# Two layers of a conditioned transformer on one core: the first MLP's activation by ScalarE's Silu in one step

**Profile.** How to read it: one execution, slowest core, us unless ns; L and a number is a source line. 1 busy time by engine, 2 the same in 40 slices (tenths; PEclk the granted TensorE clock), 3 DMA queues, 4 the chain that set the end, 5 groups by cost and what they waited for, 6 DMA issues and landing times.

```text
span 200.4 us, 5562 instructions
## 1 busy us (share of the span) xinstructions
PE 163.5 (82%) x2176; PEld 126.5 (63%) x2176; DVE 138.8 (69%) x382; ACT 85.6 (43%) x195; POOL 121.2 (60%) x215
## 2 busy tenths in 40 slices
PE   7597966979797969999999999996788388555792
PEld 2373645847655946896897789686487247343582
DVE  6601327267879988989989998898979865753301
ACT  3134171543653356665575665655254143230000
POOL 4310102028699699959959967994994979580100
PEclk9759699999999999999999999999999757996558
DMA  5961465999980000000000000000000000000000
GB/s 152 226 212 25 137 181 170 248 264 232 228 179 3 3 3 3 2 0 18 3 0 18 3 0 5 20 0 5 15 0 3 6 9 2 3 12 3 15 0 15
DMA packets 8476, 12.15 MB, mean 61 GB/s; under 512 B 1538, under 2 KB 7170, under 8 KB 8450
## 3 DMA queue, kind: packets, MB, share of 16 engines
q1 hardware_dynamic: 8196, 11.73, 23.5%
q10 hardware_dynamic: 254, 0.07, 0.1%
HBM read 10.98 MB, written 0.81 MB: 59 GB/s over the span
## 4 chain that ended last, share of the span: by engine, by line
PE 58%; POOL 16%; DVE 14%; ACT 5%; issue 5%; DVEq 0%; POOLq 0%; ACTq 0%
POOL pa L246 11%; PE bank_f L986 8%; PE bank_a L914 7%; PE bank_b L986 6%; PE bank_e L1012 5%; PE bank_f L1003 4%; PE bank_f L1024 4%; PE bank_e L1003 2%; PE bank_e L986 2%; DVE s L673 2%; POOL rstd L367 2%; POOL pq L238 2%; PE bank_s L898 2%; ACT xmT L445 2%; PE bank_c L986 2%
## 5 line engine op out<-in xcount | busy, mean ns | idle before, releaser
L246 POOL TENSOR_TENSOR pa<-P,QKV 128x288 f32<-128x288 f32 x64 | 48.8, 791 | 1.5 <-ACT P L503 1.5
L238 POOL TENSOR_TENSOR pq<-QKV 128x288 f32<-128x288 f32 x64 | 46.3, 761 | 2.1 <-ACT QKV L499 2.1
L365 POOL TENSOR_TENSOR ve<-mv,epst 128x1 f32<-128x1 f32 x32 | 6.4, 201 | 58.8 <-DVE mv L604 58.8
L697 DVE TENSOR_REDUCE bank_d<-pa 128x36 f32<-128x576 f32 x32 | 24.0, 749 | 5.0 <-POOL pa L246 5.0
L673 DVE TENSOR_REDUCE s<-pq 128x64 f32<-128x576 f32 x32 | 22.7, 740 | 3.6 <-POOL pq L238 3.4
L367 POOL TENSOR_TENSOR rstd<-ve,mhalf 128x1 f32<-128x1 f32 x32 | 18.0, 561 | 2.5
L1024 PE MATMUL bank_f<-wp,y 32*32 32x144 f32 (+1 forms) x320 | 12.6, 303 | 5.7 <-DVE y L714 4.9
L613 DVE SCALAR_TENSOR_TENSOR bank_d<-X,mv,MOD 128x144 f32<-128x144 f32 x32 | 12.1, 394 | 7.5 <-ACT MOD L437 6.3
L986 PE MATMUL bank_f<-xmT,w1m 128*128 128x128 f32 x64 | 14.7, 317 | 1.8 <-ACT xmT L445 1.1
L914 PE MATMUL bank_a<-xmT,attn 128*100 128x128 f32 x64 | 14.7, 315 | 1.0 <-ACT xmT L445 1.0
L1003 PE MATMUL bank_f<-w,hT 128*128 128x144 f32 (+1 forms) x80 | 13.2, 317 | 2.7 <-DVE X L635 1.7
(11 more groups left out here) (128 smaller groups left out, 373.9 us busy)
## 6 DMA issues: line engine op xcount, KB each, us to landing
MOD<-kept SPq DMA_DIRECT2D x16, 216.0 KB, 5.5
MOD<-kept SPq DMA_DIRECT2D x16, 108.0 KB, 3.4
MOD<-kept SPq DMA_DIRECT2D x24, 54.0 KB, 3.3
wa<-in_wa SPq DMA_DIRECT2D x4, 270.0 KB, 5.7
w<-in_dn SPq DMA_DIRECT2D x2, 360.0 KB, 7.6
w1m<-in_up SPq DMA_DIRECT2D x2, 288.0 KB, 6.8
out<-X SPq DMA_DIRECT2D x8, 72.0 KB, 1.6
X<-in_x SPq DMA_DIRECT2D x1, 432.0 KB, 7.2
```

The costliest lines, as they stand in the source:

```text
L238: return engine.tensor_tensor(pq[:, hs], q.unsqueeze(2).broadcast_to([P, n, H, HD]), k.unsqueeze(1).broadcast_to([P, n, H, HD]), ALU.mult)
L246: return engine.tensor_tensor(pa[:, hs], p.unsqueeze(2).broadcast_to([P, n, HD, H]), v.unsqueeze(1).broadcast_to([P, n, HD, H]), ALU.mult)
L697: nc.vector.tensor_reduce(o1[:, hs], pa[:, hs], axis=AX.X, op=ALU.add).then_inc(S["dve_o1"], 1)
```

**Old kernel.**

| | before |
|---|---|
| median of 3 runs | 203.54 us |
| profiled execution, its own time | 202.16 us |
| its span in the profile | 200.4 us |
| PE busy | 163.5 us (82%) |
| DVE busy | 138.8 us (69%) |
| POOL busy | 121.2 us (60%) |
| ACT busy | 85.6 us (43%) |
| chain that ended last | PE 58%, POOL 16%, DVE 14%, ACT 5%, issue 5% |
| ACT's table loads, 1.283 us each | 14 |

**Reference program.**

```python
# block 0 (causal attention within a sequence, silu MLP)
mod = silu(c) @ Wa + ba;  sh_msa, sc_msa, g_msa, sh_mlp, sc_mlp, g_mlp = split(mod, 6)
x = x + g_msa * attn(ln(x) * (1 + sc_msa) + sh_msa)
x = x + g_mlp * (silu(modulated_ln(x) @ W1 + b1) @ W2 + b2)      # W1: 144 x 576
# block 1 (attention over the heads of each row, gelu MLP)
x = x + gate_msa * heads_attention(modulated_ln(x))
x = x + gate_mlp * (gelu(modulated_ln(x) @ fc1_w + fc1_b) @ fc2_w + fc2_b)
```

**Modification.** Silu takes the place of Tanh on ACT and writes hT directly. DVE's stage, the tile th, and the halving of w2 are gone; PE's waits on `dve_h` become waits on `act_h0`. The fourth sum of score products follows the third on DVE directly.

```diff
-            def tanh_hidden(t):
+            def silu_hidden(t):
+                freed(act, "pe_dn0", t)
                 act.wait_ge(S["pe_up0"], t + 1)
-                nc.scalar.activation(th[:, 0:MC - 1, :].rearrange("p m t -> p (m t)"), bank_b[:], ACT.Tanh, scale=0.5)
-                nc.scalar.activation(th[0:ML, MC - 1, :], bank_c[0:ML, 0:P], ACT.Tanh, scale=0.5).then_inc(S["act_th"], 1)
+                nc.scalar.activation(hT[0][:, 0:MC - 1, :].rearrange("p m t -> p (m t)"), bank_b[:], ACT.Silu)
+                nc.scalar.activation(hT[0][0:ML, MC - 1, :], bank_c[0:ML, 0:P], ACT.Silu).then_inc(S["act_h0"], 1)
...
-            def halve_w2():
-
-                dve.wait_ge(load["dn0"], 16)
-                nc.vector.tensor_scalar_mul(w2[0][:, 0:MC - 1, :], w2[0][:, 0:MC - 1, :], 0.5)
-                nc.vector.tensor_scalar_mul(w2[0][0:ML, MC - 1, :], w2[0][0:ML, MC - 1, :], 0.5).then_inc(S["w2half"], 1)
...
-            def silu_hidden(t):
-
-                freed(dve, "pe_dn0", t)
-                dve.wait_ge(S["act_th"], t + 1)
-                nc.vector.scalar_tensor_tensor(hT[0][:, 0:MC - 1, :].rearrange("p m t -> p (m t)"),
-                                               th[:, 0:MC - 1, :].rearrange("p m t -> p (m t)"), 1.0, bank_b[:],
-                                               ALU.add, ALU.mult)
-                nc.vector.scalar_tensor_tensor(hT[0][0:ML, MC - 1, :], th[0:ML, MC - 1, :], 1.0, bank_c[0:ML, 0:P],
-                                               ALU.add, ALU.mult).then_inc(S["dve_h"], 1)
...
                     sum_scores(t, 2)
-                if have(3):
-                    t = i - 3
-                    silu_hidden(t)
-                if have(4):
-                    t = i - 4
                     sum_scores(t, 3)
...
             def transpose_probs(t):
-                freed(pe, "dve_h", t)
+                freed(pe, "act_h0", t)
                 pe.wait_ge(S["act_p"], t + 1)
...
             def weigh_values(t):
 
-                freed(pe, "dve_h", t)
+                freed(pe, "act_h0", t)
...
-                    if i == 0:
-                        pe.wait_ge(S["w2half"], 1)
...
-                pe.wait_ge(S[("dve_h", "act_h1")[i]], t + 1)
+                pe.wait_ge(S[("act_h0", "act_h1")[i]], t + 1)
```

More of the change, by code:

```diff
@@ L165, in build @@
         xmT = [sb(f"xmT{i}", [P, KC, P]) for i in LN]
-        th = sb("th", [P, MC, P])
         hT = [sb(f"hT{i}", [P, MC, P]) for i in range(2)]
@@ L217, in build @@
                 "pe_pT act_pT pe_av dve_rs dve_ctx pe_cxT act_cxT pe_pr0 dve_g0 dve_x0 "
-                "pe_up0 act_th dve_h pe_dn0 dve_g1 dve_x1 "
+                "pe_up0 act_h0 pe_dn0 dve_g1 dve_x1 "
                 "pe_qkv act_qkv dve_mx1 dve_e1 act_p1 dve_sum1 dve_ri1 dve_ctx1 dve_y1 dve_y2 pe_pr1 dve_g2 dve_x2 "
@@ L526, in turn @@
                     t = i - 2
-                    tanh_hidden(t)
+                    silu_hidden(t)
                 if have(1):
@@ L721, in turn @@
                     causal_context(t)
-                if i == 3:
-                    halve_w2()
                 if have(4):
```

**After the run.** New time over old: 1.034, so slower.

| | before | after |
|---|---|---|
| median | 203.59 us (202.13 to 205.38, 4 runs) | 210.41 us (209.19 to 219.07, 4 runs) |
| ratio to before, with its 95% interval | 1 | 1.034 (1.025 to 1.043) |
| profiled execution, its own time | 202.16 us | 209.19 us |
| its span in the profile | 200.4 us | 207.4 us |
| PE busy | 163.5 us (82%) | 164.9 us (80%) |

The account below looks back on a forecast made before the run. From 77.9 to 134.5 us nearly all PE was taken as the bound, before and behind POOL, DVE and their handovers; terms of +0.8, -0.8 and twice -0.4 us made -0.8, so 202.8 us, range 200.9 to 204.8.

Parts of the forecast that it names:

- The step that failed: On ACT, a load runs ahead of its function's wait, so Silu's load, 1.28 us, hides in 1.71 us of idle.
- the sum itself: Over the hidden tiles: +0.8, 0, -0.8, 0 for the fourth to seventh, then -0.4 twice; together -0.8 us.
- the terms of the forecast: First tile +0.8 us, second 0, third -0.8, fourth to seventh 0, turns at 134 and 151 us -0.4 each.
- The forecast's way to slower: Silu's load follows its wait: 0.7 us in each of four PE turns, 1.3 in four others, 210 us; slower 0.14.
- First two tiles: New loads before Exp: first tile +0.8 us, as PE has only 1.92 of other work; second tile 0.
- The relief of DVE: L664 and L667 leave DVE: -0.8 us at the third tile, -0.4 in each turn at 134 and 151 us.
- The activations cost: ACT keeps two passes; Silu over 128x512 was given the 0.60 us that Gelu and Tanh take each.

Follow-up runs that it names:

- one wait: The changed kernel with ScalarE's wait on pe_dn0 ahead of Silu left out: 201.22 us, ratio 0.985 (0.978 to 0.992) to the kernel before.
- the late load with DVE's part kept: The kernel before with Silu in Tanh's place and a second wait, on dve_h, ahead of that on pe_up0: 214.88 us against 203.31.

**Why the prediction was wrong.**

The kernel got slower by 3.4%, 203.59 to 210.41 us, where 202.8 us and a change within 1% were forecast. **The cause is where the table load before Silu stands: behind PE's matmuls instead of beside them.** Swapping the two waits ahead of Silu, with nothing else changed, brings the ratio to the kernel before from 1.034 (1.025 to 1.043) to 0.988 (0.982 to 0.994), and the middle turns (a turn is the time from the activation of one tile to that of the next) from 18.33 back to 17.20 us.

- **The step that failed** was that a load runs ahead of its function's wait, so that the load before Silu is hidden. It was read from Gelu, whose load ran at 95.58 and whose first pass began at 97.55. But Gelu has one wait, and the diff gives Silu two, on `pe_dn0` and, written last, on `pe_up0`, PE's hidden values. With two, the last one was an instruction of its own, and the load stood behind it. The 1.76 us in which ACT sits idle before Silu, enough for a load of 1.28, were spent waiting for leave to load. The kernel before held a warning: Exp (L481) has two waits there, and the last of them, on L480, is such an instruction, 7 times. These are its line in the kernel before and that of the wait on `pe_up0` in the kernel after (count, ns, first and last start):

```profile
L480 ACTq EVENT_SEMAPHORE  x7: 17/17/17, 36.0 to 134.5; - x7
L493 ACTq EVENT_SEMAPHORE  x7: 17/17/17, 54.1 to 164.8; - x7
```

- **With this step put right, the total came into the forecast's range, but not by its terms.** The kernel with the waits swapped took 201.63 us, and 200.9 to 204.8 was forecast (around 202.8; the sum itself, 203.54 less 0.8, is 202.7). Yet its seven turns took 1.3 us more than before, 116.58 against 115.29, where the terms of the forecast gave 0.4 less, so the 201.63 doesn't bear out the sum. The next points say which terms were off.
- **The forecast's way to slower** named just this mechanism and 210 us: Silu's load behind its wait, so that Exp ends 1.28 us later against 0.55 us to spare, 0.7 in four turns bound by PE and 1.3 in four others. It was given a chance of 0.14. Its total came true, its terms did not: the three middle turns grew by 1.12 to 1.13 each, the first two by 2.4 and 3.3, the third by nothing (-0.1), the last by 2.5. Those seven add 11.4 us, while the span grew by 7.0 only; the difference is in the stretches before the first activation (+3.4) and behind the eighth (-7.8). Ahead of the first, where the chain holds nothing that was changed, PE's matmuls ran at another pace: the hidden matmuls just before it took 2.02 us before and 3.05 after. Behind the eighth the granted clock was 0.74 in the mean before and 0.88 after, and 1.7 us of the 7.8 is that POOL's last products, which carry the chain there, no longer had the late activation ahead of them (they began 3.14 us behind it, before 4.82). So the agreement with 210 us is partly luck.
- **0.73 of a middle turn's 1.13 us was in that sum** (1.28 less 0.55), and the rest came with the wait. From the end of PE's hidden matmuls (those that write the MLP's hidden values) to the end of Exp it was 4.07 us (108.99 to 113.06) instead of 2.73 (100.25 to 102.98); less the 0.55 to spare, and with 0.14 from Exp's end to the transposes, PE waited 0.93. And the group of matmuls after the wait took 0.63 us on the chain, where it took 0.44 with PE running through.
- **First two tiles.** The forecast was +0.8 and 0, from the loads before Exp that are new there. With the load before Silu early, the two turns take 14.73 and 14.96 us, +1.1 and +0.3 against 13.64 and 14.63: right in kind, 0.6 us short. With it late they take 16.07 and 17.89: 1.3 more each for the load (in the first it stands ahead of the second Silu but not of the first one, in the second it delays Exp), and 1.6 more in the second, where PE's clock fell (last section).
- **The relief of DVE** was to give 0.8 us in the third turn and 0.4 in each of the turns at 134 and 151 us, the last of the seven and the one behind them. It gave 0.1 in the third, nothing in the last of the seven, and 0.3 behind them. With Tanh kept, no load added and DVE's part gone, the seven turns took 115.38 us against 115.29, turn 2-3 18.68 against 18.79 and the last 16.81 against 16.79. Behind the eighth activation POOL's last products began on the chain after 4.82 us in the kernel before and in both kernels with Silu and DVE's part kept, and after 4.49 to 4.56 in the three with DVE relieved whose load is early or absent. The chain of the kernel before did run through `DVE hT L664` at 66.90, but taking 0.78 us out of it shortened POOL's wait for its next stage by only 0.1 us: POOL was idle 1.72 us ahead of it before, and 1.61 with DVE relieved. With the load late the relief shows more, since DVE's part then followed the late activation on the chain: the middle turns are 18.50 us with it and 18.33 without. A piece on the chain is worth its length only if no second path is close behind; which of them took over wasn't tested.

These are the table loads on ACT of the kernel before (line, operation, count, busy, mean ns, idle ahead):

```profile
L508 ACT ACT_TABLE_LOAD x7 | 9.0, 1283 | 0.1
L481 ACT ACT_TABLE_LOAD x4 | 5.1, 1283 | 0.1
L503 ACT ACT_TABLE_LOAD x2 | 2.6, 1283 | 0.0
L426 ACT ACT_TABLE_LOAD x1 | 1.3, 1283 | 1.8 <-issue 1.8
```

and of the kernel after:

```profile
L494 ACT ACT_TABLE_LOAD x8 | 10.3, 1283 | 13.9 <-PE bank_c L963 13.9
L480 ACT ACT_TABLE_LOAD x7 | 9.0, 1283 | 0.1
L508 ACT ACT_TABLE_LOAD x7 | 9.0, 1283 | 0.1
L503 ACT ACT_TABLE_LOAD x2 | 2.6, 1283 | 0.0
L425 ACT ACT_TABLE_LOAD x1 | 1.3, 1283 | 1.8 <-issue 1.8
```

Silu shares a set neither with Gelu nor with Exp: 8 loads before it and 3 more before Exp. That Silu shares none with Exp was assumed rightly. The column to watch is the last: beside the first load of the program (1.8 us, with no releaser that the profile shows), only L494's has idle time ahead of it, 13.9 us, and it names PE. Here that idle time is the load waiting for data which only its function needs.

The activations cost what was forecast: Silu over 128x512 took 598 ns, as Tanh (597) and Gelu (598) do. The Trainium skill, "ScalarE activation tables: per-element evaluation and per-set limits", section "What a function is on this engine", says that the choice of table does not change the instruction's cost. It also puts two functions in different sets one load of 1283 ns apart. This trace agrees with both. How much of those 1283 ns reached the kernel's time was set by where the load stood: the middle turns grew by nothing with the load before Silu early, and by 1.13 us with it late.

What stays open: with the load early, the new form was faster than the kernel before by 1.5% (interval 0.8 to 2.2) with one wait and 1.2% (0.6 to 1.8) with the two swapped, though its turns are 1.3 us longer in the profiles. Some 0.3 us of it is the relief of DVE behind the eighth activation. The rest must lie ahead of the first activation or behind the eighth, where single profiles scatter by several microseconds; it was not found.

**What to carry to other kernels.**

Before a function from another table set is brought in, count the waits ahead of it, and don't look at the idle time alone. If there are two, put first the one that comes late and last the one that has long been fulfilled, or leave out a wait that another implies, and then see in the timeline whether the load begins before that idle time or behind it. A hiding place that a trace shows for one load holds for another only if both have the same waits.

**What the runs showed of the hardware.**

The longest stalls of PE were followed by a second price. After the late load in turn 1-2 (from the second tile's activation to the third's), these windows of the kernel after (each of 4 us: busy time of the engines, granted clock as a share of full speed, DMA) show PE busy for 2.01 us, and the clock then at 0.57 in the mean, so for most of the window at the lower of its two levels, 1.2 GHz:

```profile
core 0: us, PE busy (x) PEld busy (x) DVE busy (x) ACT busy (x) POOL busy (x), PEclk, DMA share, GB/s
54.00:58.00 4.00, 2.01 (x17) 1.78 (x16) 3.07 (x6) 3.79 (x5) 2.84 (x5) 1.00 1.08 228
58.00:62.00 4.00, 3.70 (x46) 3.45 (x46) 0.21 (x1) 2.52 (x7) 1.54 (x2) 0.57 0.83 173
62.00:66.00 4.00, 2.67 (x97) 1.97 (x82) 3.56 (x14) 1.23 (x5) 2.76 (x5) 1.00 0.03 8
```

In the chain of the same kernel the transposes behind Exp and the second matmul of the MLP in that turn take 1.04 and 2.42 us:

```profile
58.30 1.04 PE bank_b L918 x4
59.35 2.42 PE bank_e L978 x10
```

In the middle turn, at 113 us, they took 0.63 and 1.23. With the waits swapped, the same stage kept the clock at 1.00:

```profile
core 0: us, PE busy (x) PEld busy (x) DVE busy (x) ACT busy (x) POOL busy (x), PEclk, DMA share, GB/s
52.00:56.00 4.00, 3.10 (x26) 2.60 (x24) 2.90 (x4) 2.74 (x5) 3.92 (x7) 1.00 1.07 233
56.00:60.00 4.00, 3.06 (x94) 2.66 (x97) 2.87 (x12) 2.67 (x7) 2.15 (x5) 1.00 0.83 171
```

The profile of the late load with DVE's part kept shows 0.57 in that window as well. So some 1.6 us of the 3.3 that turn 1-2 lost is the clock's (1.04 + 2.42 less 0.63 + 1.23). It fell once more in the last of the seven turns, with 2.5 us lost: PE was busy 1.15 us from 146 to 150 us, the clock was 0.57 from 150 to 154, and the second matmul of the MLP took 2.06 us, where a middle turn has 1.23. From 42 us to the eighth activation the granted clock was 0.97 in the mean in the two kernels with the late load, and 1.00 in the other five. The stall of 0.93 us in each middle turn did not lower it.

The clock also goes with the scatter of single executions. Behind the eighth activation PE was busy for only 31.4 of 49.1 us in the kernel before, and the clock falls at a different point in each profile. The hidden matmuls of the last tile took 3.75 us in the chain of the kernel before:

```profile
190.29 3.75 PE bank_f L986 x16
```

and 2.02 us in that of the kernel with Silu and DVE's part kept:

```profile
188.91 2.02 PE bank_f L986 x16
```

From the eighth activation to the end the profiles took 49.1 us (before) at a mean granted clock of 0.74, 48.3 (one wait) and 44.5 (waits swapped) at 0.77, 44.9 (Silu, DVE's part kept, second wait) at 0.77, 43.8 (Silu, DVE's part kept) and 43.5 (Tanh) at 0.83, and 41.3 (after) at 0.88. So 1 us is not to be read from the spans of two profiles.

A switch of tables in the middle of other work took 1.31 us here, from the end of Silu's second pass (111.11) to the start of Exp (112.42). The Trainium skill, "ScalarE: Activation LUTs", section "What ACT_TABLE_LOAD costs", gives about 1283 ns for the load and about 1380 ns of drain, 2.66 us in all for each switch. The load agrees (1283 ns in all 25). The 2.66 us do not: 1.31 us leave no room for such a drain, and the measurement decides.
